# A linear-attention block: q and v projected by one set of matmuls with 512 columns, and the context matmuls moved behind the next k projection

**Profiler page.** How to read it: one execution, slowest core, us unless ns; L and a number is a source line. 1 busy time by engine, 2 the same in 40 slices (tenths; PEclk the granted TensorE clock), 3 DMA queues, 4 the chain that set the end, 5 groups by cost and what they waited for, 6 DMA issues and landing times.

```text
span 91.1 us, 2069 instructions
## 1 busy us (share of the span) xinstructions
PE 85.9 (94%) x690; PEld 83.4 (92%) x690; DVE 70.4 (77%) x178; ACT 54.8 (60%) x153; POOL 59.3 (65%) x103
## 2 busy tenths in 40 slices
PE   5999999999999999999999999999999999999920
PEld 5987799999999999999999999999999898999910
DVE  0356999679997599899979969596949719999870
ACT  2405246928736977977997694848484499249200
POOL 6450055396995898299499658499839900879970
PEclk9999999999999999999999999999999999999999
DMA  2999998000000000000000000003000300000566
GB/s 21 310 328 324 348 428 362 24 0 0 0 4 0 11 0 0 0 4 0 0 7 0 0 0 0 7 0 115 0 0 0 115 11 4 0 0 9 221 252 209
DMA packets 4188, 7.09 MB, mean 78 GB/s; under 512 B 465, under 2 KB 1873, under 8 KB 4050
## 3 DMA queue, kind: packets, MB, share of 16 engines
q1 hardware_dynamic: 3744, 6.69, 20.9%
q10 hardware_dynamic: 434, 0.28, 1.0%
HBM read 4.87 MB, written 2.10 MB: 76 GB/s over the span
## 4 chain that ended last, share of the span: by engine, by line
PE 71%; POOL 14%; issue 9%; POOLq 1%; ACT 1%; ACTq 0%
PE ps_y L374 6%; PE ps_y L361 6%; POOL x_all L963 6%; PE ps_v L291 5%; PE ps_v L295 5%; PE ps_v L293 5%; PE ps_x L230 4%; PE ps_k L217 4%; PE ps_k L284 3%; PE ps_k L281 3%; PE ps_k L282 3%; PE ps_q L295 3%; PE ps_q L293 3%; PE ps_q L291 3%; PE ps_t L331 3%
## 5 line engine op out<-in xcount | busy, mean ns | idle before, releaser
L918 POOL TENSOR_SCALAR xhat<-x_all,rstd,nmr 128x256 f32<-128x256 f32 x14 | 8.1, 585 | 7.1 <-PE ps_x L230 6.9
L908 POOL TENSOR_TENSOR rstd<-ve,minus_half 128x2 f32<-128x2 f32 x8 | 5.6, 695 | 8.8 <-ACT nm L766 8.6
L956 POOL TENSOR_TENSOR x_all<-x_all,gob 128x512 f32<-128x512 f32 x8 | 10.2, 1281 | 0.6
L963 POOL TENSOR_TENSOR x_all<-o_g,x_all 128x512 f32<-128x512 f32 x7 | 8.8, 1286 | 0.5 <-DVE o_g L594 0.5
L374 PE MATMUL ps_y<-ctx_bd,eq 128*128 128x136 f32 x64 | 8.8, 281 | 0.1
L495 DVE BATCH_NORM_STATS2 st<-x_all 128x6 f32<-128x256 f32 x16 | 5.9, 412 | 3.7 <-DMA x_all<-in_x 3.7
L507 DVE SCALAR_TENSOR_TENSOR xt_lo<-ps_x,xt_hi 128x512 fp32r<-128x512 f32 x8 | 5.5, 692 | 3.6 <-ACT xt_hi L736 3.6
L374 PEld LDWEIGHTS ps_y<-ctx_bd,eq 128*128 128x128 f32 x64 | 8.0, 191 | 0.3 <-issue 0.3
L945 POOL TENSOR_SCALAR yhat<-y,rstd,nmr 128x256 f32<-128x256 f32 x14 | 7.7, 556 | 0.7
L281 PE MATMUL ps_k<-xt_hi,wk_hi 128*128 128x256 f32 x28 | 7.9, 304 | 0.0
L534 DVE TENSOR_REDUCE qmax<-ps_q 128x32 f32<-128x512 f32 x8 | 5.4, 675 | 3.2 <-PE ps_q L295 3.2
(11 more groups left out here) (166 smaller groups left out, 280.7 us busy)
## 6 DMA issues: line engine op xcount, KB each, us to landing
out<-x_all SPq DMA_DIRECT2D x7, 256.0 KB, 2.0
x_all<-in_x SPq DMA_DIRECT2D x1, 1024.0 KB, 8.8
gate_bc<-in_cond SPq DMA_DIRECT2D x1, 1024.0 KB, 10.0
x_all<-in_x SPq DMA_DIRECT2D x2, 256.0 KB, 3.9
emb_sb<-in_emb_W SPq DMA_DIRECT2D x1, 512.0 KB, 5.7
x_all<-in_x SPq DMA_DIRECT2D x1, 512.0 KB, 6.0
wk_raw<-in_Wk SPq DMA_DIRECT2D x1, 256.0 KB, 3.1
wv_raw<-in_Wv SPq DMA_DIRECT2D x1, 256.0 KB, 4.6
```

The costliest lines, as they stand in the source:

```text
L918: ins = nc.gpsimd.tensor_scalar(xhat[:, t, :], x_all[:, b, t, :], rstd1[:, b, t:t + 1], nmr1[:, b, t:t + 1], ALU.mult, ALU.add)
L956: nc.gpsimd.tensor_tensor(x_all[:, b, :, :], x_all[:, b, :, :], gob[:, :].unsqueeze(1).to_broadcast([P, T, D]), ALU.add).then_inc(xres_don ...
L963: nc.gpsimd.tensor_tensor(x_all[:, b, :, :], o_g[:, b % 4, :, :], x_all[:, b, :, :], ALU.add).then_inc(res_done, 1)
```

**Starting point.**

| | before |
|---|---|
| median of 3 runs | 92.75 us (92.58 to 92.77) |
| the profiled execution, own time | 92.86 us |
| its span in the trace | 91.1 us |
| PE busy (matmuls) | 85.9 us, 94% |
| PEld busy (weight loads) | 83.4 us, 92% |
| DVE busy | 70.4 us, 77% |
| ACT busy | 54.8 us, 60% |
| POOL busy | 59.3 us, 65% |
| granted TensorE clock | 1.0 of full speed |

**Computes.**

```python
B, T, D = x.shape                       # 8, 256, 256; H = 16 heads, dh = 16
xn = layer_norm(x, norm_g, norm_b)
q = (xn @ Wq + bq).reshape(B, T, H, dh)
k = (xn @ Wk + bk).reshape(B, T, H, dh)
v = (xn @ Wv + bv).reshape(B, T, H, dh)
q = jax.nn.softmax(q, axis=-1)
k = jax.nn.softmax(k, axis=1)
ctx = jnp.einsum('bnhd,bnhl->bhdl', k, v)
y = jnp.einsum('bnhd,bhdl->bnhl', q, ctx).reshape(B, T, D)
emb_out = jax.nn.silu(emb) @ emb_W + emb_b
scale, shift = jnp.split(emb_out, 2, axis=-1)
h = layer_norm(y, sn_g, sn_b) * (1.0 + scale) + shift
h = jax.nn.silu(h) @ out_W + out_b
return x + gate_msa * h
```

**Change tried.** The weights of q and v lie side by side in one tile, and each matmul multiplies a tile of tokens by both, into one PSUM bank per tile of tokens (q in its first half, v in its second); entry 0 keeps two separate projections. TensorE's list is put in a new order: context of entry b - 1 comes after the k projection of entry b and the transpose of q, the transpose of y now stands ahead of the transpose of x, and the joint projection comes after attend. In VectorE's list silu moves ahead of q_max, and mask_context to behind the next k_max and split_s. In ScalarE's list copy_v moves to the end of the iteration and waits for q_shift; half_h and hi_s move forward.

```diff
@@ -47,8 +47,12 @@
 
         w_raw = {n: sb(f"w{n}_raw", [P, C, D]) for n in "qkvo"}
         w_f = {n: sb(f"w{n}_f", [P, C, D]) for n in "qkv"}
-        w_hi = {n: sb(f"w{n}_hi", [P, C, D], F32R) for n in "qkvo"}
-        w_lo = {n: sb(f"w{n}_lo", [P, C, D], F32R) for n in "qkvo"}
+        w_hi = {n: sb(f"w{n}_hi", [P, C, D], F32R) for n in "ko"}
+        w_lo = {n: sb(f"w{n}_lo", [P, C, D], F32R) for n in "ko"}
+
+        for parts, side in ((w_hi, "hi"), (w_lo, "lo")):
+            parts["qv"] = sb(f"wqv_{side}", [P, C, 2 * D], F32R)
+            parts["q"], parts["v"] = parts["qv"][:, :, 0:D], parts["qv"][:, :, D:2 * D]
         emb_sb = sb("emb_sb", [P, C, 2 * D])
         NV = 2 * B + 14
         vec = sb("vec", [P, NV])
@@ -120,10 +124,11 @@
 
         ps_x = psum("ps_x", [P, C, N])
         ps_k = psum("ps_k", [P, C, N])
-        ps_q = psum("ps_q", [P, T, D])
-        ps_v = psum("ps_v", [P, T, D])
         ps_t = psum("ps_t", [P, T, D])
         ps_s = psum("ps_s", [P, C, N])
+
+        ps_qv = psum("ps_qv", [P, T, 2 * D])
+        ps_q, ps_v = ps_qv[:, :, 0:D], ps_qv[:, :, D:2 * D]
 
         ps_y = psum("ps_y", [P, 2, 512])
         ps_c = ps_y[:, :, NC0:NC0 + P]
@@ -198,11 +203,12 @@
 
         def halves(bank):
 
-            return bank.rearrange("p a n -> p (a n)").rearrange("p (a n) -> p a n", a=2)
-
-
-        out_bank = {b: ps_v for b in range(L - LAG + 1)}
-        out_bank.update({L - 4: ps_k, L - 3: ps_q, L - 2: halves(ps_t), L - 1: ps_k})
+            bank = bank if len(bank.shape) == 2 else bank.rearrange("p a n -> p (a n)")
+            return bank.rearrange("p (a n) -> p a n", a=2)
+
+
+        out_bank = {b: halves(ps_qv[:, 0, :]) for b in range(L - LAG + 1)}
+        out_bank.update({L - 4: ps_k, L - 3: halves(ps_qv[:, 1, :]), L - 2: halves(ps_t), L - 1: ps_k})
 
         ps_c_last = ps_k[:, :, 0:P]
         yt_last = (ps_x, ps_y[:, 1, :].rearrange("p (c n) -> p c n", c=C))
@@ -302,23 +308,23 @@
                                       lambda c: xt_lo[:, b % 2, c, toks], n)
                 return ins
 
-            def project_v(b):
-                if b == 0:
-                    pe.wait_ge(w_hi_done["v"], 1)
-                    pe.wait_ge(w_lo_done["v"], 1)
-                if b >= 1:
-                    pe.wait_ge(v_done, b)
+            def project_v0():
+                pe.wait_ge(w_hi_done["v"], 1)
+                pe.wait_ge(w_lo_done["v"], 1)
+                project_x(ps_v, 0, "v").then_inc(v_mm, 1)
+
+            def project_q0():
+                pe.wait_ge(w_hi_done["q"], 1)
+                pe.wait_ge(w_lo_done["q"], 1)
+                pe.wait_ge(v_done, 1)
+                project_x(ps_q, 0, "q").then_inc(q_mm, 1)
+
+            def project_qv(b):
+                pe.wait_ge(v_done, b)
+                pe.wait_ge(q_sh_done, b)
                 if b >= LAG:
                     pe.wait_ge(o_g_done, b - LAG + (1 if b < L else 0))
-                project_x(ps_v, b, "v").then_inc(v_mm, 1)
-
-            def project_q(b):
-                if b == 0:
-                    pe.wait_ge(w_hi_done["q"], 1)
-                    pe.wait_ge(w_lo_done["q"], 1)
-                if b >= 1:
-                    pe.wait_ge(q_sh_done, b)
-                project_x(ps_q, b, "q").then_inc(q_mm, 1)
+                project_x(ps_qv, b, "qv").then_inc(q_mm, 1)
 
             def transpose_ek(b):
                 pe.wait_ge(ek_done, 2 * (b + 1))
@@ -437,39 +443,34 @@
                     ins = mm(ps_s[:, 0, j * B:(j + 1) * B], emb_sb[:, c, j * P:(j + 1) * P],
                              silu_c2[:, c, :], start=(c == 0), stop=(c == C - 1))
             ins.then_inc(emb_mm, 1)
-            project_v(0)
+            project_v0()
             transpose_x(1)
             transpose_ek(0)
-            project_q(0)
-            context(0)
+            project_q0()
 
             for b in range(1, L):
                 project_k(b)
                 transpose_q(b - 1)
-                if b < LAG:
-                    project_v(b)
-                else:
+                context(b - 1)
+                if b >= LAG:
                     pe.wait_ge(v_done, b)
                     project_out(b - LAG)
+                if b >= 2:
+                    transpose_y(b - 2)
                 transpose_x(b + 1)
-                if b >= 2:
-                    transpose_y(b - 2)
                 attend(b - 1)
-                if b >= LAG:
-                    project_v(b)
+                project_qv(b)
                 transpose_ek(b)
-                project_q(b)
-                context(b)
 
             project_k(L)
             transpose_q(L - 1)
-            project_q(L)
-            project_v(L)
+            context(L - 1)
+            project_qv(L)
+            attend(L - 1)
+            transpose_ek(L)
+            transpose_y(L - 2)
             transpose_q(L)
-            transpose_ek(L)
-            attend(L - 1)
             context(L)
-            transpose_y(L - 2)
             attend(L)
             project_out(L - 5)
             pe.wait_ge(ctx_bd_done, B)
@@ -531,6 +532,8 @@
 
             def q_max(b):
                 dve.wait_ge(q_mm, b + 1)
+                if b == 0:
+                    dve.wait_ge(v_done, 1)
                 dve.tensor_reduce(qmax[:, :, :], ps_q[:, :, :].rearrange("p t (h d) -> p t h d", d=DH),
                                   AX.X, ALU.max).then_inc(qmax_done, 1)
 
@@ -538,10 +541,9 @@
                 dve.wait_ge(qmax_done, b + 1)
                 if b >= 1:
                     dve.wait_ge(qt_mm, b)
-                dve.tensor_tensor(q_sh[:, :, :].rearrange("p t (h d) -> p (t h) d", d=DH),
-                                  ps_q[:, :, :].rearrange("p t (h d) -> p (t h) d", d=DH),
-                                  qmax[:, :, :].rearrange("p t h -> p (t h)").unsqueeze(2)
-                                  .to_broadcast([P, T * HEADS, DH]),
+                dve.tensor_tensor(q_sh[:, :, :].rearrange("p t (h d) -> p t h d", d=DH),
+                                  ps_q[:, :, :].rearrange("p t (h d) -> p t h d", d=DH),
+                                  qmax[:, :, :].unsqueeze(3).to_broadcast([P, T, HEADS, DH]),
                                   ALU.subtract).then_inc(q_sh_done, 1)
 
             def mask_context(b):
@@ -669,7 +671,6 @@
                                      in0=ps_s[:, 0, 0:2 * C * B].rearrange("p (j b) -> p j b", b=B), scalar=0.5,
                                      in1=embb_v.unsqueeze(2).to_broadcast([P, 2 * C, B]),
                                      op0=ALU.mult, op1=ALU.add).then_inc(emb_o_done, 1)
-            mask_context(0)
             dve.wait_ge(emb_o_done, 1)
             dve.tensor_scalar(scale_h[:, :, :], emb_o[:, 0:C, :], 0.5, 0.5, ALU.mult, ALU.add).then_inc(emb_h_done, 1)
 
@@ -687,6 +688,7 @@
                                              op0=ALU.mult, op1=ALU.add).then_inc(affine_done, 1)
                 if b >= 3:
                     split_s(b - 3)
+                mask_context(b - 1)
                 if b + 3 < B:
                     stats_x(b + 3)
                 if b == L:
@@ -698,11 +700,10 @@
                 stats_y(b - 1)
                 k_reciprocal(b)
                 variance_y(b - 1)
+                if b >= 2:
+                    silu(b - 2)
                 q_max(b)
                 q_shift(b)
-                mask_context(b)
-                if b >= 2:
-                    silu(b - 2)
 
             q_max(L)
             q_shift(L)
@@ -775,8 +776,10 @@
                                      scale=-1.0).then_inc(ve2_done, 1)
 
             def copy_v(b):
-                act.wait_ge(v_mm, b + 1)
-                if b >= 1:
+                if b == 0:
+                    act.wait_ge(v_mm, 1)
+                else:
+                    act.wait_ge(q_sh_done, b + 1)
                     act.wait_ge(ctx_mm, b)
                 nc.scalar.activation(v_tok[:, :, :], ps_v[:, :, :], ACT.Identity).then_inc(v_done, 1)
 
@@ -858,8 +861,6 @@
             mask_rec(0)
 
             for b in range(1, L):
-                if b >= 3:
-                    hi_s(b - 3)
                 exp_q(b - 1)
                 exp_k(b)
                 hi_x(b + 1)
@@ -867,12 +868,13 @@
                     moments_x(b + 3)
                 if b >= 2:
                     tanh_h(b - 2)
-                copy_v(b)
+                    half_h(b - 2)
+                moments_y(b - 1)
+                if b >= 2:
+                    hi_s(b - 2)
                 copy_ek(b)
                 mask_rec(b)
-                moments_y(b - 1)
-                if b >= 2:
-                    half_h(b - 2)
+                copy_v(b)
                 if b == 2:
                     act.wait_ge(affine_done, 2)
                     nc.scalar.activation(h_full[:, :, :], h_scale[:, L - 2:B, :], ACT.Identity,
@@ -880,12 +882,11 @@
                     nc.scalar.activation(h_full_bias[:, :, :], h_bias[:, L - 2:B, :], ACT.Identity,
```

(22 more changed lines are left out.)

**Estimate beforehand.** TensorE bounds the kernel before; after, a loop through three engines adds 0.6 us per iteration, 3.1 us over five, less perhaps 0.3 us from wider matmuls: 95.5 us, with 8 chances in 10 between 92.2 and 97.6 us.

**Effect.** Slower: a run takes 3.9% more time than it did.

The changed kernel takes 96.19 us (median of 5 runs, 96.09 to 96.32) against 92.62 us before (92.49 to 92.77), measured on the same chip: a ratio of 1.0386, with a 95% interval of 1.0364 to 1.0409. It is 3.57 us slower.

A forecast was written before the change was run, and what follows sets the result against it.

The forecast's parts named there:

- TensorE is gapless before, and wider matmuls save about 11 ns per pair, 0.9 us in all: TensorE, 94% busy, bounds the loop before; merging 12 pairs in each of seven iterations saves 0.13 us per iteration.
- a loop through scale_y, silu, q_shift, copy_v, context, the two transposes and split_x closes, 8.48 us against 7.86: Each iteration waits through three engines: 4.14, 0.60, 0.2, 0.98, 0.46 and 2.10 us, so 0.6 us more per iteration.
- the first and the last iteration give back 0.3 us: Outside the five full iterations (2 to 6), wider matmuls in the first and last iteration return perhaps 0.3 us.
- a wait for copy_v: Context can start only after copy_v, which now waits for q_shift: 0.60 us plus 0.2 us for two signals.
- the place in ScalarE's list: copy_ek and the reciprocal mask stand ahead of copy_v in ScalarE's queue and may add some tenths.

**Why the prediction was right on the side and wrong on the places.**

The changed kernel took 96.19 us against 92.62 us. The forecast was 95.5 us, with a range of 92.2 to 97.6 us, so the side and the range held. Three of its steps missed. Two of them, the cost of the loop and that of the first and the last iteration, missed in opposite directions, and by luck nearly cancelled.

**The main cause, as the runs show it.** A matmul with 512 columns costs and saves nothing against two with 256; the new order of the lists costs the time, in three places. In iterations 2 to 6 (1.16 us of the 3.40 us by which the span grew) TensorE is no longer gapless. With only the transposes of x and y put back into their old order the kernel took 95.11 us, 1.08 us less; 0.87 us of that lie in iterations 2 to 6 by the trace, and iteration 3 fell from 8.15 to 7.91 us. In iteration 1 (1.33 us) attend waited 0.97 us for mask_context(0), VectorE's masking of the context, which had been put behind three small operations on the embedding; the transpose of q waited 0.28 us. With the three operations moved out of the way the kernel took 95.63 us, 0.56 us less. At the last entry (0.85 us) TensorE's waits grew from 0.65 to 1.50 us: context waited 0.24 and 0.54 us for copy_v, ScalarE's copy of v out of PSUM, and attend 0.72 us, where it had waited 0.34 us. With q and v in two banks again and copy_v earlier in ScalarE's list, no wait for copy_v was left and the kernel took 95.14 us, 1.05 us less, of which the trace puts 0.62 us into the last entry and 0.56 us into iterations 2 to 6. This edit and the one to the transposes shorten the same iterations, so their gains do not add: all three edits together gave 94.16 us, 2.03 of the 3.57 us.

**Step: TensorE is gapless before, and wider matmuls save about 11 ns per pair, 0.9 us in all.** The first half was right: iterations 2 to 4 before had a period of 7.83 to 7.85 us without a gap. The size was wrong. 256 columns took 118 ns per matmul; ten of 512 columns took 2.35 us from the third load of a joint projection to the next transpose (47.60 to 49.95), 235 ns each. That is about 1 ns per pair, and 3.25 us against 3.28 us for the stretch of an iteration that holds v, q and the transpose between them. With 256-column matmuls in the new order the kernel took 96.21 us, the same as with 512. The step took the gap between 0.9 and 1.0 columns per cycle for a fixed cost per matmul. In these rows it is a rate: 2.2 columns per ns at either width, at the full granted clock.

**Step: a loop through scale_y, silu, q_shift, copy_v, context, the two transposes and split_x closes, 8.48 us against 7.86.** The loop is real, and in iterations 5 and 6 it sets the period. The rows from one scale_y to the next add to the measured 9.50 us: 4.04 to the end of q_shift, 0.73 to context, 0.89 for context, 1.43 for the output projection, 0.43 for the transpose of y and 1.98 from the transpose of x on. The size was off: without the output projection and with 0.38 for the transpose of y it is 8.02 us and not 8.48. The excess of 0.46 us is spread over all its terms: 0.10 in the stretch to q_shift, 0.07 in copy_v and its signals, 0.09 in context and 0.08 in the transpose of y, where the recorded length of a group of weight loads (0.98 and 0.46 us) stood for the distance between the starts of two groups (0.89 and 0.38 us), and 0.12 from the transpose of x to scale_y. So an iteration from 3 on lost 0.2 to 0.3 us and not 0.6 us, and iteration 2 lost 0.08 us.

**What the step missed in iterations 3 and 4.** There, another loop was longer, 8.14 to 8.15 us, by the rows of iteration 4: from the k projection to k_max (VectorE's maximum over k) 1.74, to split_s (which reads the bank that the transpose of y writes) 0.61, to the transpose of y 0.80, and from there 4.99 us of TensorE's own list back to the k projection. With silu cut to a few tokens, so that VectorE's stretch lost 0.5 us, these two iterations stayed at 8.15 us, and the kernel took 95.62 us; a loop through silu alone would have let them fall. The cause is that v's projection, 1.42 us, and the transpose of x, 0.43 us, no longer stand between the k projection and the transpose of y, while context, 0.89 us, does; the transpose of y then comes about 0.35 us too early for split_s (3.15 us from the k projection, against some 2.8 us of TensorE's own work), and the transpose of x, which needs nothing of it, is held up behind it.

**Step: the first and the last iteration give back 0.3 us.** This was wrong in sign: together they cost 2.18 us. The prediction looked at the steady loop and took its ends for quiet. The overestimate of the loop, 3.1 us against 1.16 us measured, and this miss nearly cancelled, and that is why the total came out near.

**The forecast of a wait for copy_v was right; at the last entry most of it came from ScalarE's list.** Context waited 0.24 us for it in iterations 3 to 6. It is made to wait for q_shift because q and v now share banks: VectorE reads q there, and ScalarE v. The Trainium skill ("PSUM — Partial Sum Buffer", section "PSUM bank collisions raise a hardware error") states that two engines may not use one bank in the same partitions at once, reads included. No run here shows that: an early copy_v out of a shared bank was not tried, and the run with early copy_v had two banks. But q_shift was not the last thing that copy_v waited for. In iterations 3 to 6 it started 0.09 us after q_shift, right behind ScalarE's mask of reciprocals, and in the run with the transposes swapped 0.03 to 0.04 us after q_shift, so by these rows q_shift alone would have let it start about 0.06 us sooner, an estimate. At the last entry it started 0.44 us after q_shift, right behind copy_ek, ScalarE's copy of the exponentials of k. There the place in ScalarE's list, which the prediction named as worth some tenths, made most of the 0.54 us.

**What stays open.** With all three edits 1.5 us remain over the kernel before. The trace puts 0.66 us of them into iteration 1 (8.07 against 7.41 us), with waits of 0.27 us for q_shift(0) and 0.26 us for mask_context(0). Another 0.37 us lie in iterations 2 to 6: with the three edits the transpose of x begins 1.02 us after context in iteration 4, whose loads take 0.89 us, and 0.11 us after ScalarE's exponential has read the transposed q out of the bank that both transposes write. The rest lies mostly at the last entry. Which edit would remove these waits was not tested. That q_shift(0) is waited for because context(0) left its place ahead of the k projection is read from the order of the list, and only argued.

**What to carry to other kernels.**

Before merging matmuls to save their number, read from two starts whether a narrow one costs a fixed part or only its columns: here two of 256 columns cost what one of 512 does. When an order of work is moved on an engine without gaps, ask of each operation which other work had covered its wait; and put the transpose or matmul whose inputs are ready ahead of the one that waits, since whatever stands behind it in the list is held up as well. Sum a loop by distances between starts, and go through the first and the last iteration by name, since a steady loop says nothing of them.

**What the runs showed of the hardware that was not expected.**

A VectorE operation on 16 elements per partition with both inputs in SBUF took 1.28 us while GpSimd ran an operation of 1.27 us that began 0.01 us earlier; before the change the same operation took 0.18 us, after GpSimd's had ended, and 0.35 us when it was moved later, beside an operation of GpSimd that ended about 0.02 us ahead of it. The neighbouring h_scale, also with two SBUF inputs, took 0.87 us before the change, when it began during that same operation of GpSimd, and 0.16 us after the change, ahead of it. The Trainium skill ("SBUF — State Buffer", section "Who interferes with whom") states that a VectorE instruction with two SBUF inputs contends with a GpSimd instruction that reads SBUF, and that the port pair they share is an exclusive lock; these rows agree, for each delayed operation ended within 0.03 us of GpSimd's.

The profile put the wait of the transpose of y once to GpSimd's yhat, in the run with two banks and an early copy_v (0.30 us in iteration 4), although yhat had ended at 45.12 us and split_s, which that transpose waits for too, only at 45.36, 0.12 us ahead of the transpose at 45.48. Where an operation waits for several engines, the ends of all of them have to be looked up.
